# Delta-rule layers: the query scaling on ScalarE, the second query turn after the second solution

**Trace summary.** How to read it: one execution, slowest core, us unless ns; L and a number is a source line. 1 busy time by engine, 2 the same in 40 slices (tenths; PEclk the granted TensorE clock), 3 DMA queues, 4 the chain that set the end, 5 groups by cost and what they waited for, 6 DMA issues and landing times. The chain is left out here.

```text
span 2761.4 us, 43176 instructions
## 1 busy us (share of the span) xinstructions
PE 2307.8 (84%) x16130; PEld 1347.7 (49%) x16130; DVE 1925.6 (70%) x4406; ACT 1214.8 (44%) x1999; POOL 648.1 (23%) x612
## 2 busy tenths in 40 slices
PE   6756878878878999997799999879689999987698
PEld 2232333333333444434577777654367777765343
DVE  2345777777776777766899999822599999972432
ACT  4545666556652222234444444425344444432332
POOL 0003777777750000002111122100211222110000
PEclk9877899899897999998999999969799999987799
DMA  1000000000010000001222222210122222221000
GB/s 37 0 10 1 0 0 0 1 0 0 1 47 0 0 0 1 0 29 24 40 55 48 53 54 48 47 28 0 23 47 51 51 52 48 47 47 30 0 1 30
DMA packets 280816, 65.84 MB, mean 24 GB/s; under 512 B 272969, under 2 KB 274466, under 8 KB 280226
## 3 DMA queue, kind: packets, MB, share of 16 engines
q1 hardware_dynamic: 280610, 63.09, 11.5%
HBM read 44.20 MB, written 18.86 MB: 23 GB/s over the span
## 5 line engine op out<-in xcount | busy, mean ns | idle before, releaser
L1047 POOL TENSOR_TENSOR ma_hc<-ma_state,ma_c 128x508 f32<-128x508 f32 x256 | 297.5, 1187 | 220.1 <-DVE ma_state L1147 139.7
L2239 DVE TENSOR_TENSOR fw_lane_x<-fw_lane_x,fw_lane_p 128x126 f32<-128x126 f32 (+22 forms) x992 | 295.1, 297 | 26.2
L2246 DVE TENSOR_TENSOR fw_lane_p<-fw_lane_a,fw_lane_x 128x126 f32<-128x126 f32 (+22 forms) x992 | 271.6, 274 | 26.0
L892 PE MATMUL ma_ps_y<-ma_hc,const 128*128 128x508 f32 x480 | 227.5, 605 | 0.1
L1251 ACT ACTIVATE ex_sig<-ex_gate,ex_gate_scaled 128x508 f32<-128x508 f32 x128 | 87.6, 684 | 275.4 <-PE ex_gate L1221 275.4
L1147 DVE TENSOR_TENSOR_SCAN ma_state<-ma_da,ma_ps_dbx 128x510 f32<-128x510 f32 x176 | 203.7, 1199 | 0.4
L1810 PE MATMUL fw_p<-fw_w,xn 128*127 128x512 f32 (+1 forms) x384 | 142.8, 517 | 35.2 <-DVE fw_qk L2219 27.9
L2090 ACT ACTIVATE fw_u_new<-fw_p 64x512 f32<-64x512 f32 x128 | 75.3, 589 | 219.4 <-PE fw_p L1945 185.7
L1134 DVE TENSOR_TENSOR ma_ps_dbx<-ma_ps_b,ma_dtx 128x508 f32<-128x508 f32 x176 | 112.4, 685 | 71.9 <-PE ma_ps_b L866 71.4
L1753 POOL MEMSET fw_k_rows<- 128x512 f32 x4 | 2.0, 525 | 650.7 <-POOLq L81 650.7
L1770 POOL TENSOR_TENSOR fw_kb_first<-fw_k_rows,fw_kb_scale 127x512 f32<-127x512 f32 x32 | 33.4, 1043 | 507.5 <-DVE fw_kb_scale L2197 507.5
(11 more groups left out here) (324 smaller groups left out, 5083.8 us busy)
## 6 DMA issues: line engine op xcount, KB each, us to landing
fw_lane_a<-fw_a_dram SPq DMA_DIRECT2D x64, 256.0 KB, 3.8
fw_a_dram<-fw_a_t SPq DMA_DIRECT2D x128, 64.0 KB, 1.9
fw_x_dram<-fw_lane_x SPq DMA_DIRECT2D x64, 128.0 KB, 2.9
fw_x_rows<-fw_x_dram SPq DMA_DIRECT2D x128, 64.0 KB, 2.1
fw_x_t<-fw_x_dram SPq DMA_DIRECT2D x128, 64.0 KB, 2.2
x_in<-in_x SPq DMA_DIRECT2D x4, 512.0 KB
ex_gate_up<-in_gate_up SPq DMA_DIRECT2D x1, 2048.0 KB
out<-h SPq DMA_DIRECT2D x1, 2032.0 KB, 6.2
```

The source lines that it names most:

```text
L892: pe.matmul(y_sum[h][:, 0:W2], k.ident, hc[(2 * n + h) % 8][:, :], start=False, stop=n == DS - 1).then_inc(s["y_add"], 2 if n - 1 in PAIRE ...
L1047: pool.tensor_tensor(two(hc[m % 8][:, :]), state[m % 4][:, :, 1:L + 1], two(c_kept[n % 4][:, :]), ALU.mult).then_inc(s["hc"], 1)
L2239: dve.tensor_tensor(below, below, p, ALU.add).then_inc(inverted[j], 1)
L2246: dve.tensor_tensor(p, lane_a[1 - par][:, j:j + 1, j + 1:BLOCK].to_broadcast(shape), lane_x[1 - par][:, 0:shape[1], j:j + 1].to_broadcast( ...
```

**Starting point.**

- median of 3 runs: 2766.52 us (2761.32 to 2766.57)
- the profiled execution: 2763.19 us, its span 2761.4 us
- whole span: PE, DVE, ACT, POOL busy: 84%, 70%, 44%, 23%
- 2050 to 2455 us (delta-rule layer): PE, DVE, ACT, POOL busy: 373.61, 370.30, 193.34, 84.23 of 405 us; PE clock granted 1.00
- 1278 to 1860 us (the other delta-rule layer and what follows): PE clock granted: 0.93
- the query scaling, L1776 on POOL, 127x512: x64, 1044 ns each
- ACT, 127x512 exponential (L2064) and 127x16 exponential (L2115): 0.63 us, 0.17 us

**Reference program.**

```python
q = jax.nn.softmax(q, axis=-1)
k = jax.nn.softmax(k, axis=-1)
beta = jax.nn.sigmoid(beta)
def step(W, inp):
    qt, kt, vt, bt = inp
    wk = jnp.einsum('bhde,bhe->bhd', W, kt)
    v_new = bt * (vt - wk)
    W = W + jnp.einsum('bhd,bhe->bhde', v_new, kt)
    out = jnp.einsum('bhde,bhe->bhd', W, qt)
    return (W, out)
```

**Modification.** The two multiplications of the query rows leave GpSimd's list. ScalarE does them instead, as eight activations per chunk (one per head, 127x64, with a scale per partition): the first chunk's after the copy of the first `a` matrix, the second chunk's after the first solution of the second chunk. On TensorE the turn of the second chunk's queries moves from before `join_rest(1)` to after `solve_second(1)`, and the first half of `sum_qk(0, ...)` moves ahead of `join_rest(1)`. ScalarE's copy of the turned second queries moves behind its copy of the second solution.

```diff
@@ gpsimd
-                for u in chunks:
-                    pool.wait_ge(s["recip_q"], c + u + 1)
-                    pool.tensor_tensor(q_rows[u][0:C], q_rows[u][0:C], wide(total["q"][u][:, :, :]), ALU.mult)\
-                        .then_inc(s["rows_q"], 1)
@@ tensor
                 turn("q", 0, q_rows[0], TURN_Q[0], "rows_q", "k_t", c + 2)
                 solve_first(1)
-                turn("q", 1, q_rows[1], TURN_Q[1], "rows_q", "a_t", c + 2)
+                sum_qk(0, 0)
                 join_rest(1)
-                sum_qk(0, 0)
                 sum_qk(0, 1)
                 solve_second(1)
+                turn("q", 1, q_rows[1], TURN_Q[1], "rows_q", "a_t", c + 2)
                 second_outputs()
                 sum_qk(1, 0)
                 sum_qk(1, 1)
@@ scalar
+                def scaled_q(u):
+                    if prepares:
+                        act.wait_ge(s["recip_q"], c + u + 1)
+                        for h in range(NH):
+                            ins = act.activation(q_rows[u][0:C, h], q_rows[u][0:C, h], ACT.Copy,
+                                                 scale=total["q"][u][:, h, 0:1])
+                        ins.then_inc(s["rows_q"], 1)
@@
                 solved(0, 0)
                 copy_a(0)
+                scaled_q(0)
                 solved(0, 1)
                 copy_a(1)
@@
                 turned("q", 0, TURN_Q[0], q_t_first)
                 solved(1, 0)
+                scaled_q(1)
+                solved(1, 1)
                 turned("q", 1, TURN_Q[1], q_t_last[b % 3])
-                solved(1, 1)
                 outputs(1)
```

**Estimate beforehand.** A loop through TensorE and VectorE was taken to bound a stage of about 32.5 us. The new order's 12 us over 28 full stages, less 1 or 2 in the filling stages, gave 2776 us, range 2763 to 2784.

**After the run.** New time over old: 1.0046, so close to no change.

The changed kernel takes 2773.82 us (median of 6 runs, 2772.14 to 2777.5); the kernel before, run beside it, 2761.78 us (median of 6, 2761.05 to 2766.57). The ratio is 1.0046 with a 95% interval of 1.0036 to 1.0056: slower by about 12 us.

What follows compares the result with a forecast made beforehand.

Steps and rivals of the forecast that it cites:

- the cost of the full stages: In each of 28 full stages the last score sum and the masks come 0.42 us later, 12 us in all.
- the stages that fill the pipeline: Filling stages, where VectorE runs alone, were to take 1 or 2 us off the 12 us.
- ScalarE's scalings: Eight scalings per chunk take 1.2 to 1.7 us, fit idle times before the second solutions, and cost nothing.
- VectorE's relief: Removing GpSimd's multiplications frees some 1.4 us of VectorE per stage, which only lengthens its waits for TensorE at residual additions.
- The order on TensorE: Half a score sum before the second solution gains 0.16 us; the turn behind it costs 0.58, so 0.42 us later.

**Why the prediction of a slower kernel was right, and which terms were not.**

The forecast was 2776 us, 9.5 us over the time before; measured were 2773.82 us, 12.0 us over the kernel before in the runs beside it. The direction and the size came out, but two terms of the sum were wrong, in opposite directions: the cost of the full stages was given at twice what it came to, and the stages that fill the pipeline, which cost most, stood in it as a gain. A stage is one round of the pipeline, which takes in one batch; 14 in each of the two layers are full, with three batches at work.

**The main cause.** Two things make the kernel slower. In the 28 full stages the turn of the second queries stands behind the second solution on TensorE, on the path that sets the stage, which grows from 32.52 to 32.74 us. In the first stage of each layer, where the pipeline fills and there is no other work to hide it, ScalarE's scalings and the new order stand in the chain, and the filling grows from 65.4 and 64.3 to 69.8 and 69.6 us. The filling took 9.7 us more and the full parts 5.7 in the two profiled executions. With only the full stages changed the kernel was 6.3 us over the one before (ratio 1.0021, 1.0012 to 1.0031); with only the filling changed, 8.8 us (ratio 1.0029, 1.0018 to 1.0040). The filling is thus the larger part, if not by more than the intervals allow.

**VectorE's relief is worth nothing in a full stage: right.** The prediction read it from VectorE's waits of about 0.5 us for TensorE at both residual additions. With the scaling left out entirely, VectorE was busy 28.36 us instead of 29.80 in a stage, the stage was 32.54 us against 32.52, and the kernel took 1.0001 times the time before (0.9991 to 1.0010). The waits at the additions rose from 8.6 to 21.9 us in nine stages, 1.48 us per stage, and took all of it.

**ScalarE's scalings cost nothing in a full stage: right, with a low estimate.** The prediction put them at 1.2 to 1.7 us and into ScalarE's pauses. Eight scalings of 127x64 took 2.00 us and fell into idle times of 2.5 and 2.9 us, of which 0.6 and 1.4 us are left. With the new order but the scalings on GpSimd a full stage took 32.75 us, with them on ScalarE 32.74.

**The order on TensorE: the right mechanism, mis-sized.** The prediction gave 0.42 us per stage: the solution 0.16 us earlier, the turn 0.58 us behind it. Measured were 0.18 us earlier and 0.39 us for the turn, 0.21 together. The prediction names no row for the 0.58 us. A turn that was followed by a gap took about that: 0.59 us from its weight loads to the next ones, 1562.90 to 1563.49 in the kernel before. In an unbroken row of matrix multiplications the four transpositions take 0.39 us from the start of their weight loads to the start of the next. Over 28 stages that is 6 us instead of 12; the full parts of the two layers in the trace grew by 5.7 us, and with only the full stages changed the kernel was 6.3 us slower.

**The stages that fill the pipeline: the wrong sign.** The prediction took 1 or 2 us off for them, "where VectorE runs alone". That holds for the second stage of each layer: without GpSimd beside it, it takes 32.44 us instead of 33.65. It leaves out the first stage, which grew from 24.71 and 23.62 us to 30.31 and 30.09. Of this the order makes 1.3 us (26.02 and 24.91 with the order alone): two turns ahead of two sums hide a copy of ScalarE, a turn and its sum, one pair behind the other, hide none. The rest comes with the scalings on ScalarE. This is ScalarE's timeline in the first stage of the changed kernel (L2079 copies the `a` matrices, L2072 is the scaling, L2065 the copy of turned queries; start, duration, engine, line, operation, operands, number of instructions, idle time before and its releaser):

```profile
1277.03 1.02 ACT L2079 ACTIVATE fw_a_t<-fw_p 128x1024 f32<-128x1024 f32 x1 [0.90 <-PE fw_p L1851]
1277.95 2.00 ACT L2072 ACTIVATE fw_q_rows<-fw_q_rows,fw_total_q 127x64 f32<-127x64 f32 x8
1279.86 1.00 ACT L2079 ACTIVATE fw_a_t<-fw_p 128x1024 f32<-128x1024 f32 x1
...
1281.22 0.60 ACT L2065 ACTIVATE fw_q_t_first<-fw_p 128x512 f32<-128x512 f32 x1 [0.36 <-PE fw_p L1836]
1281.71 2.01 ACT L2072 ACTIVATE fw_q_rows<-fw_q_rows,fw_total_q 127x64 f32<-127x64 f32 x8
...
1285.12 0.60 ACT L2065 ACTIVATE fw_q_t_last<-fw_p 128x512 f32<-128x512 f32 x1 [1.41 <-PE fw_p L1836]
```

and this is what TensorE does at the same time (L1836 is a turn, L1867 a score sum):

```profile
1280.10 1.08 PE L1836 MATMUL fw_p<-const,fw_q_rows 128*128 128x128 f32 x4 [2.22 <-ACT fw_q_rows L2072]
...
1281.96 2.08 PE L1867 MATMUL fw_p<-fw_q_t_first,fw_kb_t 64*128 64x128 f32 x16 [0.78 <-ACT fw_q_t_first L2065]
1283.97 1.12 PE L1836 MATMUL fw_p<-const,fw_q_rows 128*128 128x128 f32 x4
...
1285.87 2.08 PE L1867 MATMUL fw_p<-fw_q_t_last,fw_kb_t 64*128 64x128 f32 x16 [0.78 <-ACT fw_q_t_last L2065]
```

Before, GpSimd scaled both chunks beside the other engines' work, the second by 1281.91, and both were ready when TensorE came to turn them at 1283.18. Now the first scaling stands ahead of the copy of the second matrix and TensorE waits 2.22 us for it; the second scaling starts only behind the copy of the first turn. In the full stages each scaling lies in a pause in which ScalarE waits for a solution; in the first stage there is no solution to wait for. The score sums besides took 2.08 us where they take 1.16 at the full clock: behind that wait TensorE ran at the lower of its two levels, 1.2 GHz (granted clock 0.50 from 1280.10 to 1289.00). The first stage's mean granted clock was 0.69 in both layers of the changed kernel, against 0.76 and 0.82 before.

In the kernel with only the filling changed, TensorE ran at the full clock behind the wait in one layer, and that first stage took 27.92 us at a mean of 0.79; in the other the clock fell, and it took 30.44 us at 0.69. So the order adds 1.3 us, the scalings 1.9 us by the stage with the full clock behind the wait (27.92 against 26.02 with the order alone, at 0.77), and some 2.5 us more come with the lower clock, in three of the four such first stages seen (two of the changed kernel, two with only the filling changed). Whether the waits bring the lower clock about is open. In two of the three it fell behind a wait of 2.2 us for the first scaling. In the third TensorE waited 1.41 us for the first scaling and 0.73 for the second before it fell, and in the stage where it did not fall the waits were 1.41 and 0.74.

**The range.** 2763 to 2784 us held the time. That the forecast came so close is in part luck: 6 us too much for the full stages and about 11 us too little for the filling cancel in part, and an otherwise equal draining and beginning of the program differ by 2 to 4 us from one execution to another.

**What to carry to other kernels.**

A gap that hides moved work in the full stages of a pipeline is often missing in the stages that fill it: write the sum for the first stages by themselves, since 5 us in each of two fillings weigh more than 0.2 us in each of 28 full stages. Relief for an engine is worth what its waits say: if it already waits for another at every meeting point, the relief turns into longer waits. Where an instruction's cost in an unbroken row counts, take it from the start of its weight loads to the start of the next ones, not from a place where a wait follows.

**What the runs showed of the hardware.**

- Eight scalings of 127x64 on ScalarE, each independent of the others, took 2.00 us in a row although each lasts 338 ns by itself: they start about 0.24 us apart ((2.00 - 0.34) / 7). ScalarE's exponential over the same tile as a whole, 127x512, lasted 0.63 us, so eight instructions by heads took about three times as long as one over all of it. The Trainium skill, "ScalarE: Activation LUTs", section "What ACT_TABLE_LOAD costs", puts an activation with a per-partition bias at about 280 ns and 0.833 ns per element, by its figures an estimate of 333 ns for 64 elements; the 338 ns of the page of this profile agree, though here it is the scale that comes from a tile.
- VectorE's updates of the inverse, which read two tiles in SBUF, stall beside GpSimd's multiplications: one over 128x128 took 1.01 us in the kernel before, where its neighbours took 0.30. Without the scalings on GpSimd VectorE is busy 1.44 us less per stage with the same number of instructions (91). The Trainium skill, "GPSIMD Engine Reference", section "8. Key points", says that the two engines share their SBUF interfaces and that VectorE's instructions with two SBUF inputs are among those that suffer; this trace agrees.
- The granted clock differs between executions of the same instructions and is worth microseconds: a full stage of 32.53 us took 35.16 at a mean granted clock of 0.87, and the draining of the second layer 33.40 us at 0.76 and 35.54 at 0.69. A difference of 2 us between two traces has to be looked up part by part before it is put down to a change.
